# Second feed-forward of a two-layer block: low-rank products added into the weights, slots unrolled, two weight chunks split a slot earlier

## What was changed

The low-rank product A times B is added to each dequantised weight tile before the tile is split, so no low-rank product is left in the rounds. A and B are stacked over 96 partitions (high, low and high copies), so that one matmul gives what `mm3` gives in three. The bias of `down` becomes a row of the weights. All 11 tiles, high and low, stay in SBUF for both groups. The first tiles are made in the last slots, and `up(0)` and `up(1)` move to the last slot and behind it. The slots are no longer in a loop. Of a key head's four output weight chunks, two are split in the first slot rather than the second.

```diff
+STACK = 96
+DELTA_AT = {0: (3,), 1: (4,), 2: (5,), 3: (6,), 4: (7,), 5: (8,), 6: (9, 10)}
...
     def weights(kind, *ks):
-        put(*[("CH", kind, k) for k in ks], when={"K": j == 0 < n and kv, "W": j == 1, "Q": j == 5 and kv}[kind])
-    def ffn(*qs):
-        put(*[("FC", q) for q in qs], when=n >= STEPS - 2)
+        put(*[("CH", kind, k) for k in ks], when={"K": j == 0 < n and kv, "W": j == (0 if ks[0] == 0 else 1), "Q": j == 5 and kv}[kind])
+    def ffn(at, *what):
+        put(*what, when=n == at)
...
+    ffn(STEPS - 6, ("FZ", 0))
-    weights("W", 0, 1)
...
         put("QN", when=s2)
+        ffn(STEPS - 2, ("FU", 0))
         put("WO", when=n > 0)
         head(3, "EX", "NR")
-        ffn(0, 1, 2, 3)
         put("DA")
+        weights("W", 0, 1)
+        ffn(STEPS - 2, ("FV", 0))
+        ffn(STEPS - 4, ("FA", 2), ("FA", 3), ("FZ", 1))
         keys(*range(2, nk))
...
         keys(1)
+        ffn(STEPS - 1, ("FU", 1))
...
         keys(2)
+        ffn(STEPS - 1, ("FV", 1))
...
-        ffn(4, 5, 6)
         put("WO")
         put("DA")
+        ffn(STEPS - 5, ("FA", 0), ("FA", 1))
+        ffn(STEPS - 3, "FB")
...
     put("QK", when=s2)
+    ffn(STEPS - 2, ("FH", 0))
+    ffn(STEPS - 1, ("FH", 1), "UP")
     put("E", "DB")
+    ffn(STEPS - 2, ("FL", 0))
+    ffn(STEPS - 1, ("FL", 1))
...
-def slots(eng, tallies, slot):
-    slot(0, 0)
...
-    with eng.Fori(0, LOOPS - 1) as g:
...
+def slots(eng, slot):
+    for n in range(STEPS):
+        slot(0, n)
...
+        STAGE = [RAWF[:, 0:1024], REL[:, :], PBF[:, 0:1024], PBF[:, 1024:2048]]
...
+            def load_tile(j):
+                if j >= 4:
+                    sp.wait_ge(fw_split, j - 3)
+                sp.dma_start(STAGE[j % 4], wd_dram[:, j * 1024:(j + 1) * 1024]).then_inc(in_fw[j % 4], 16)
...
+            def low_tile(j):                                   # GpSimd
+                hold(pool, fw_high, j + 1, p_passed)
+                e.tensor_tensor(tile(FW_LO[j]), STAGE[j % 4], tile(FW_HI[j]).bitcast(F32), ALU.subtract)\
+                    .then_inc(fw_split, 1)
...
+            def high_tile(j):                                  # ScalarE
+                act.wait_ge(delta_added, 2 * max(j, FT - 1 if j == FT - 2 else 0) + 2)
+                e.activation(tile(FW_HI[j]), STAGE[j % 4], ACT.Copy).then_inc(fw_high, 1)
...
+            def add_delta(j, down):                            # VectorE
+                dve.wait_ge(delta_full, 2 * j + down + 1)
+                dve.wait_ge(in_fw[j % 4], 16 * (j // 4 + 1))
+                half = STAGE[j % 4][:, down * 512:down * 512 + 512]
+                e.tensor_tensor(half, half, delta_bank(j, down)[:, :], ALU.add).then_inc(delta_added, 1)
...
+            def delta_up(j):                                   # TensorE
...
+                for kt in range(KT):
+                    last = e.matmul(WB[:, kt * P:(kt + 1) * P], r(AU + kt * P, P, STACK), r(BU + j * P, P, STACK),
+                                    start=True, stop=True)
+                last.then_inc(delta_full, 1)
+            def delta_down(j):
...
+                e.matmul(delta_bank(j, 1)[:, :], r(AD + j * P, P, STACK), r(BD, D, STACK), start=True, stop=True)\
+                    .then_inc(delta_full, 1)
...
-                    mm3(T[kk % 2][:, :], r(LB_H + j * P, P, RANK1), r(LB_L + j * P, P, RANK1), r(XLA, 512, RANK1),
-                        r(XLA + 512, 512, RANK1), False, True).then_inc(t_full, 1)
...
-                    mm3(VB[:, :], r(DLA_H + j * P, P), r(DLA_L + j * P, P), r(o, 512), r(o + 512, 512),
-                        j == 0, j == FT - 1).then_inc(x2_ready, 1)
...
-                pe.wait_ge(z_low, tg + 1)
-                for tt in range(4):
-                    mm3(y_psum(tt), r(ZT + tt * P, P, RANK1 + 1), r(ZT + 512 + tt * P, P, RANK1 + 1),
-                        r(DLB_H, D, RANK1 + 1), r(DLB_L, D, RANK1 + 1), False, True)\
-                        .then_inc(d_full, 1)
+            slots(pe, slot)
+            delta_up(2)
+            up(1)
+            delta_down(2)
+            output1(0, STEPS, STEPS + OT_BASE, T_LAST, T[T_LAST % 2])
+            for u in range(2 * FT):
+                for j in DELTA_AT.get(u, ()):
+                    delta_up(j)
+                    delta_down(j)
+                down(u)
+                if u + 2 < 2 * FT:
+                    up(u + 2)
```

More of the change, by code:

```diff
@@ L46 @@
 ARENA = 21504
[L48 to L55, removed]
+FW_HI = (0, 2, 10, 16, 3, 8, 18, 20, 22, 12, 14)
+FW_LO = (1, 5, 11, 17, 4, 9, 19, 21, 23, 13, 24)
+X2 = 6144
+BU, AD, AU, BD = 12288, 13696, 15104, 15616
+STACK = 96
 C_ID = 0
@@ L93 @@
 QL1 = NL0
[L94 to L101, removed]
+L_LA, L_LB, L_DLA, L_DLB = 0, 512, 1920, 3328
+DELTA_AT = {0: (3,), 1: (4,), 2: (5,), 3: (6,), 4: (7,), 5: (8,), 6: (9, 10)}
 MAX_AT = {0: (0, 1, 2), 1: (3, 4, 5), 2: (6, 7, 8), 3: (9, 10, 11), 4: (12, 13), 5: (14, 15)}
@@ L292, with up_at, down_count @@
 AT, T_LAST, S_END, W_END, PV_END, NCHUNK = _tables()
-T_LAST, T_END = T_LAST, T_LAST + 1
-QFF = QL1 + NCHUNK
+T_UP1, T_LAST = T_LAST, T_LAST + 1
+def up_at(u):
+    return AT[STEPS - 1, "UP"] if u == 0 else T_UP1 if u == 1 else T_UP1 + u
+def down_count(u):
+    return u + 1 if u < FT - 1 else u
 def w1_place(kind, k):
@@ L344, in link @@
         self.settle()
-def slots(eng, tallies, slot):
-    slot(0, 0)
-    start = [t.n for t in tallies]
-    probe = []
-    with eng.Fori(0, LOOPS - 1) as g:
[L353 to L364, removed]
+def slots(eng, slot):
+    for n in range(STEPS):
+        slot(0, n)
 def program(nc, x, w0, w1, codes, absmax, lora, consts, rows, rel, out):
@@ L424, in program @@
         CODES = DQ[:, 0, :].bitcast(I32)
-        Y1 = [K2F[:, tt * D:(tt + 1) * D] for tt in range(4)]
+        RAWF = RAW[:, :, :].rearrange("p a n -> p (a n)")
+        VSF = VS[:, :, :].rearrange("p a n -> p (a n)")
+        STAGE = [RAWF[:, 0:1024], REL[:, :], PBF[:, 0:1024], PBF[:, 1024:2048]]
         IDENT = C[:, C_ID:C_ID + P]
@@ L441, in program @@
         in_absmax = sem("in_absmax")
-        in_fw = [sem(f"in_fw{k}") for k in range(2)]
+        in_lora = sem("in_lora")
+        in_fw = [sem(f"in_fw{k}") for k in range(4)]
         in_x1 = [sem(f"in_x1{k}") for k in range(4)]
@@ L492, in program @@
         x2_ready = sem("x2_ready")
-        z_ones = sem("z_ones")
-        z_high = sem("z_high")
-        z_low = sem("z_low")
+        pad_set = sem("pad_set")
+        lora_zero = sem("lora_zero")
+        stack_high = sem("stack_high")
+        stack_low = sem("stack_low")
+        delta_full = sem("delta_full")
+        delta_added = sem("delta_added")
         d_full = sem("d_full")
-        d_free = sem("d_free")
         y_scaled = sem("y_scaled")
@@ L528, in raw_view, with y_psum, tile, up_weights @@
             return v.rearrange("p (k n) -> p k n", k=2) if kind == "K" else v
-        def y_psum(tt):
-            return S[tt // 2][:, tt % 2 * D:(tt % 2 + 1) * D]
+        def y_psum(u):
+            if u in (4, 5):
+                return (VB, WB)[u - 4][:, :]
+            a = u % 4 if u < 4 else u - 6
+            return S[a // 2][:, a % 2 * D:(a % 2 + 1) * D]
+        def tile(block):
+            return R[:, block * 1024:(block + 1) * 1024] if block < 21 else K2[:, (block - 21) * 1024:(block - 20) * 1024]
+        def up_weights(half, j, kt):
+            return tile((FW_HI, FW_LO)[half][j])[:, kt * P:(kt + 1) * P]
+        def down_weights(half, j):
+            return tile((FW_HI, FW_LO)[half][j])[:, 512:1024]
+        def delta_bank(j, down):
+            return VB if down and j >= 2 else WB
         def y_bank(t):
@@ L618, in _, with copies3, columns @@
                 w1_first("Q", 0, k)
-            def ff_chunk(q):
-                lowrank, src, _, _, n, np_ = FF_CHUNKS[q]
-                raw(QFF + q, (lora if lowrank else wd_dram)[0:np_, src:src + n], np_)
+            def copies3(dst, src_):
+                for c in range(3):
+                    sp.dma_start(dst(32 * c), src_).then_inc(in_lora, 16)
+            def columns(off, n):
+                v = RAWF[:, off:off + n * STACK].rearrange("p (k n) -> p k n", k=n)
+                return lambda c: v[:, :, c:c + RANK1]
+            def load_tile(j):
+                if j >= 4:
+                    sp.wait_ge(fw_split, j - 3)
+                sp.dma_start(STAGE[j % 4], wd_dram[:, j * 1024:(j + 1) * 1024]).then_inc(in_fw[j % 4], 16)
             def load_codes(g, i):
@@ L660, in slot @@
                 if j == 0:
[L661 to L668, removed]
+                    w1_next("W", g, i, 0)
+                    w1_next("W", g, i, 1)
+                if known == STEPS - 6:
+                    sp.wait_ge(lora_zero, 2)
+                    copies3(columns(0, KT), lora[:, L_LA:L_LA + 512].rearrange("p (k n) -> p k n", k=KT)[:, :, 0:RANK1])
+                    copies3(columns(KT * STACK, FT),
+                            lora[:, L_DLA:L_DLA + FT * P].rearrange("p (k n) -> p k n", k=FT)[:, :, 0:RANK1])
```

(186 more changed lines are left out.)

177 lines of the change are left out of this document (47 added, 130 removed).

## What the kernel has to compute

```python
w_up = dequant_nf4(w_up_codes, w_up_absmax, (H, D)).T            # D = 512, H = 1376
y1 = x1 @ w_up + b_up + x1 @ w_up_lora_a @ w_up_lora_b           # R = 16
x2 = jax.nn.relu(y1)
w_down = dequant_nf4(w_down_codes, w_down_absmax, (D, H)).T
y2 = x2 @ w_down + b_down + x2 @ w_down_lora_a @ w_down_lora_b
...
x = x + s * silu(y2)                                             # s: the attention
```

## Baseline

| | |
|---|---|
| median of 3 runs | 1597.39 us (1587.45 to 1636.24) |
| profiled execution | 1586.98 us, span 1585.2 us |
| TensorE busy | 1457.6 us (92%), 7580 matmuls |
| VectorE, ScalarE, GpSimd busy | 1009.1, 863.4, 620.5 us |
| mean granted TensorE clock | 0.959 of full speed |
| chain that ended last | PE 65%, DVE 8%, issue 6%, ACT 3% |

### Profiler output for the unedited kernel

One profiled execution on the slowest core, in us unless ns is written; L12 is line 12 of the kernel. 1 busy time (PEld: TensorE's weight loads), 2 busy tenths in 40 slices (PEclk: granted clock), 3 DMA queues, 4 the chain that ended last, 5 costly groups with the idle time before them and its releaser, 6 DMA issues.

```text
span 1585.2 us, 25762 instructions
## 1 busy us (share of the span) xinstructions
PE 1457.6 (92%) x7580; PEld 1128.0 (71%) x7580; DVE 1009.1 (64%) x1831; ACT 863.4 (54%) x2168; POOL 620.5 (39%) x930
## 2 busy tenths in 40 slices
PE   4988985689999998999999899999999999799997
PEld 3853332568878887877878787787888777667775
DVE  5466637467776776777777677767776777641322
ACT  3113662366667665666666566666666666532221
POOL 5000004354545434454543454544454435223342
PEclk9975996799999999999999999999999999999998
DMA  5000003110110102011010101201110010132240
GB/s 163 1 1 1 1 1 126 43 41 1 55 42 27 37 20 70 20 37 55 14 45 31 51 19 37 68 1 55 33 36 29 14 54 27 36 119 73 61 133 27
DMA packets 32233, 67.59 MB, mean 43 GB/s; under 512 B 3361, under 2 KB 7585, under 8 KB 32082
## 3 DMA queue, kind: packets, MB, share of 16 engines
q1 hardware_dynamic: 32082, 65.79, 13.1%
HBM read 55.82 MB, written 9.96 MB: 41 GB/s over the span
## 4 chain that ended last, share of the span: by engine, by line
PE 65%; DVE 8%; issue 6%; ACT 3%; POOL 1%; DMA 0%; DVEq 0%; POOLq 0%; ACTq 0%
PE T L1581 8%; PE T L1583 7%; PE T L1582 7%; PE T L1878 6%; PE S L1581 5%; PE S L1583 5%; PE S L1582 5%; PE VB L1581 4%; PE VB L1583 3%; PE WB L1581 3%; PE VB L1582 3%; PE WB L1583 3%; PE WB L1582 3%; DVE R L1289 2%; PE T L1786 1%
## 5 line engine op out<-in xcount | busy, mean ns | idle before, releaser
L733 POOL TENSOR_TENSOR RI<-SM,C 128x1 f32<-128x1 f32 x256 | 159.3, 622 | 465.6 <-ACT PB L979 464.3
L1384 DVE CUSTOM_DVE_ANT_0 PB<-S,REL,SLC 128x128 f32<-128x128 f32 (+7 forms) x256 | 205.2, 814 | 87.2 <-PE S L1583 83.4
L979 ACT ACTIVATE PB<-PB,NM 128x128 f32<-128x128 f32 (+7 forms) x256 | 198.8, 777 | 76.2 <-DVE NM L1384 71.2
L1289 DVE TENSOR_TENSOR R<-T,R 128x512 fp32r<-128x512 f32 x288 | 198.2, 689 | 44.7 <-ACT R L1037 27.1
L1037 ACT ACTIVATE R<-T 128x512 fp32r<-128x512 f32 x288 | 170.7, 594 | 99.6 <-PE T L1878 98.3
L734 POOL TENSOR_SCALAR PB<-PB,RI 128x128 f32<-128x128 f32 (+7 forms) x256 | 195.6, 764 | 46.8 <-POOL RI L733 40.5
L1878 PE MATMUL T<-C,PB 128*128 128x128 f32 x1152 | 177.2, 276 | 10.4 <-DVE R L1289 6.7
L1878 PEld LDWEIGHTS T<-C,PB 128*128 128x128 f32 x1152 | 134.1, 140 | 48.3 <-DVE R L1289 22.1
L958 ACT ACTIVATE JUNK<-WB 128x128 bf16<-128x128 f32 x256 | 67.4, 278 | 98.1 <-PE WB L1583 98.1
L1581 PE MATMUL T<-R 128*128 128x512 f32 (+1 forms) x278 | 116.4, 419 | 4.6 <-DVE R L1501 1.4
L1581 PE MATMUL S<-R 128*128 128x512 f32 (+4 forms) x296 | 112.4, 380 | 4.3 <-DVE R L1250 1.7
(11 more groups left out here) (208 smaller groups left out, 3650.1 us busy)
## 6 DMA issues: line engine op xcount, KB each, us to landing
RAW<-w SPq DMA_DIRECT2D x86, 256.0 KB, 2.8
PB<-dequantised SPq DMA_DIRECT2D x20, 512.0 KB, 3.6
DQ<-codes SPq DMA_DIRECT2D x16, 352.0 KB, 3.4
DQ<-absmax SPq DMA_DIRECT2D x16, 352.0 KB, 3.0
dequantised<-DQ SPq DMA_DIRECT2D x16, 352.0 KB, 2.3
PB<-x SPq DMA_DIRECT2D x16, 256.0 KB, 3.3
x_scratch<-PB SPq DMA_DIRECT2D x8, 256.0 KB, 3.1
PB<-x_scratch SPq DMA_DIRECT2D x8, 256.0 KB, 4.7
```

The lines of the kernel that those rows point to most:

```text
L733: ch.link(e.tensor_tensor(RI[:, k:k + 1], SM[:, k:k + 1], C[:, C_EXP + 5:C_EXP + 6], ALU.pow))
L979: e.activation(pb(m, a, 0, L), pb(m, a, 0, L), ACT.Exp, scale=-1.0, bias=NM[:, k:k + 1], accum_out=SM[:, k:k + 1]).then_inc(exp_done, 1)
L1289: e.tensor_tensor(r(o + 512, 512), bank[:, :], rf(o, 512), ALU.subtract).then_inc(t_free, 1)
L1384: e.tensor_tensor_reduce(out=pb(m, a, 0, L), in0=bank[:, 0:L], in1=REL[:, TOK - L:TOK], scale=SLC[:, a:a + 1], scalar=3.0e38, op0=ALU.add, ...
```

## Forecast, written ahead of the run

The prediction took TensorE, without idle time after the attention slots, as the bound there. Net matmuls 32, loop ends 10, last-slot waits 6 and z wait 1.5 summed to 49 us, from 1587 to 1597: about 1542 us, range 1526 to 1564.

## On the chip

The edit saved 3.3% of the run time.

The kernel after takes 1541.12 us in the median of 4 runs (1530.87 to 1558.88), the kernel before 1592.42 us in the median of 4 (1583.87 to 1636.24). The ratio is 0.967, with a 95% interval from 0.958 to 0.977: faster by 37 to 67 us. The ratios and intervals in this document leave out executions over 1.5% longer than the fastest of the same kernel. The profiled execution took 1543.14 us and spans 1541.4 us.

A forecast was written before the change was run, and what follows sets the result against it.

The forecast's parts named there:

- matmuls removed: In the second feed-forward: 180 low-rank and 17-row matmuls removed at 0.2415 us each, 43.5 us gained.
- narrow and delta matmuls added: On TensorE: eleven added matmuls of 512 columns cost 2.7 us, 59 narrow ones (44 for deltas, 15 transposes) 8.9 us.
- wait for the low half of z: TensorE's wait for the low half of z goes, 1.5 us gained.
- loop ends: In the attention slots: straight code removes three loop ends, TensorE stops of at most 3.4 us each, 10 us gained.
- waits in and behind the last slots: TensorE waited 8.0 and 1.4 us in the last two slots; first up product and deltas fill the last, 6 us gained.
- tiles "should stay hidden": Each tile's additions and splits on other engines, about 5 us, hide behind 5.8 us of matmuls per tile.
- move of two weight chunks: Splitting two output weight chunks in another slot changes nothing on TensorE.
- TensorE full in the feed-forward, so every matmul counts in full: After the attention slots TensorE has no idle time, so each matmul removed there saves its full time.
- One price of 0.2415 us for every matmul: In the second feed-forward: a round of 7.24 us is 30 matmuls of 512 columns, 0.2415 us each.
- Added matmuls at the price of transposes, 0.15 us: The 59 narrow added matmuls cost what transposes of 128 columns do, 0.15 us each, 8.9 us.
- The route to slower: First feed-forward group: late tiles bring TensorE's lower clock, 64 us more plus 20 us gaps, about 1626 us; slower chance 0.02.

## Review

### Why the prediction held, and which of its terms were off

The main cause of the gain is TensorE's shorter list in the second feed-forward. A round there is one up and one down product for 128 hidden features. Rounds fell from 7.24 to 5.44 us, 22 times, which is 39.6 us. Six matmuls a round put back into the kernel after, with everything else of the change in place, brought the round to 7.24 us again and cost 38.6 us. The second cause is the loop over the 64 slots, the pieces of the attention: with its slots merely written out the kernel before was 14.0 us shorter in the slots and the same behind them (in total 1571.85 against 1603.79 us, ratio 0.973 to 0.991).

The prediction was 1542 us and the median is 1541.12. The sum of its terms, 49 us, lies beside 51.3 us between the medians, but the agreement to 1 us is partly luck: the stages from slot 1 on gained 57.6 us between the two profiles, and the first layer, whose matmuls the change leaves alone, took 13.7 us more there, at a lower clock (0.80 against 0.86 in the first 200 us). By term, in us gained; what no run isolated is worked out from the distances of starts in the two profiles:

| term | predicted | measured or worked out |
|---|---|---|
| matmuls removed | 43.5 | 50.8 = 39.6 (rounds) + 5.5 (24 of x times A at 0.227) + 5.7 (24 on 17 rows) |
| narrow and delta matmuls added | -11.6 | -9.2 = 11 x 0.68 + 1.7 (15 transposes) |
| wait for the low half of z | 1.5 | 1.6 (a distance of 1.87 in place of 0.23) |
| loop ends | 10 | 14.0 (slots written out) |
| waits in and behind the last slots | 6 | 6.5, what is left of the 44.5 of the stage from slot 59 on |
| tiles "should stay hidden" | 0 | -5.2 (undone by moving tile 10's deltas) |
| move of two weight chunks | 0 | -1 |

Point by point:

- **TensorE full in the feed-forward, so every matmul counts in full.** Right. The second group of the kernel after has no wait, and six matmuls a round put back cost 38.6 us.
- **One price of 0.2415 us for every matmul.** This is the step that missed, by 7 us. It came from dividing a round of 7.24 us by its 30 matmuls, which mixes two prices. With only the three 16-row matmuls left out of a round it was 1.12 us shorter, 0.37 us each; with three on 128 rows left out, 0.68 us, 0.227 each. The row of the trace that tells it is the start distance: 0.32 us on going into the 16-row group and on coming out, 0.34 behind its first matmul and 0.35 behind the first one back on 128 rows. The Trainium skill, in "TensorEngine Tiling (Array Packing)", under "Key Properties", says that changing the tiling mode drains TensorE. By that rule, if 16 and 128 rows are different modes, which no run here shows, the longer distances belong to the change between them, and the trace agrees where it can: inside the group, where the rows stay the same, 0.23 us is seen again. The change removed all matmuls on 16 and 17 rows. Its own deltas, the low-rank products that go into the weight tiles, have 96 rows and show no such distance: four of 128 columns and one of 512 took 0.68 us together.
- **Added matmuls at the price of transposes, 0.15 us.** A little too dear: a tile's four narrow delta matmuls took 0.40 us, and with the one of 512 columns 0.68 in place of 0.84.
- **Three loop ends at 3.4 us.** The sum of 10 us was too low, and its count was wrong. A loop of three passes returns to its head twice, and the third pass ended, without a stop, inside the stretch in which the prediction counted two stops. Each return cost about 4.85 us, since behind a stop of 3.4 us TensorE ran for 3.4 us at 1.2 GHz, which the prediction saw at other gaps and did not add here. Beyond that, eight slots in the loop took 133.8 us and more, and written out 133.1 us; which instructions of the loop body make up that 0.7 us was not tried. The Trainium skill, in "Advanced Engine Details and Errata", under "Control Flow Timing", gives 51 ns for a branch and 108 ns for a compare and branch; the trace shows 3.4 us at the return, so the time isn't the branch's own. The DMA queues for instructions moved 5 packets in the 4 us around the first stop and none in the 3.4 us before it, which fits engines that wait for instructions; no run isolated it.
- **Waits in and behind the last slots, 6 us.** The size came out, the reason is only argued. TensorE's waits from 1328 to 1420 us fell from 12.3 to 7.8 us: the 8.0 and 1.4 us of the kernel before are gone, and new ones of up to 2.4 us came. The rest of the 6.5 us would be matmuls at half clock behind the old gaps. No run put the old loads back alone.
- **Tiles stay hidden behind the rounds.** Right for all tiles but one (TensorE waited 0.3 us for GpSimd besides). The 5 us that a tile passes on the other engines fitted into rounds of 6.1 us, but round 6 makes two tiles, and both send their up delta through one PSUM bank. TensorE waited 1.89 us for the addition of the first and then had half the clock for 6.8 us. With the second tile's deltas put behind the down product, 2.7 us of matmuls later, and nothing else changed, 5.2 us came back.
- **The move of two weight chunks changes nothing.** Nearly: with it undone the slots took 1.1 us less.
- **The route to slower**, late tiles and half clock for the whole first group, did not come. One gap with half clock behind it came, for a bank and not for a late tile.

### What to carry to other kernels

Price matmuls by the distance of their starts, by shape, and look at the distances where the shape changes: a group of three thin matmuls cost 1.12 us where three full ones cost 0.68. Where TensorE is full, fold small products into the weights, and space out the helpers so that no two of them need the same PSUM bank in a row. Count a loop's return as a stop plus the matmuls at half clock behind it, about 4.85 us here, and compare kernels stage by stage when the clock of an untouched stage moves the total by nearly as much as the change does: 47 us here.

### What the runs showed of the hardware

- The first layer runs the same matmuls in all eight kernels profiled, and took from 349.5 to 396.9 us. The mean granted clock over the first 349 us went with it: 0.86 with 349.5 us, 0.85 with 349.6 and 352.2, 0.83 with 356.7 and 356.9, 0.80 with 365.9, 0.70 with 395.5 and 396.9. From slot 1 on it hardly moved the stage: 961.0 us in the kernel with the longest first layer of those without a loop, 961.2 in one of the shortest. TensorE was at 1.2 GHz in the first layer for 99 to 232 us in all. Why one execution gets more of it than another stays open.
- A short stop can cost more than itself: behind 3.43 us of standing, matmuls of 512 columns started 0.43 us apart for 3.4 us, and behind a wait of 1.89 us for 6.8 us in one kernel and for 3.4 us in another. Not every stop does: in the kernel before, behind a wait of 1.48 us near the end, they went on 0.23 to 0.31 us apart. And a fall of the clock needs no stop: in the kernel before without its 16-row matmuls, 3.4 us of matmuls came 0.43 us apart at 1485 us, after 75 us in which TensorE had no wait.
- Matmuls of 512 columns on 128 rows start 0.227 us apart; each change between 128 and 16 rows made two distances longer, by 0.09 to 0.12 us each.
